# Scores and V products in four 64x64 tiles, two score slots, and signs from ScalarE

**Profile.** The page is one execution under the profiler, slowest core; times in us unless marked ns, Lnnn a source line. Parts: engine busy times, 40 slices in busy tenths (PEclk is TensorE's granted clock), DMA queues, the critical chain, the costliest instruction groups (busy, mean ns, idle before and its releaser), DMA issues.

```text
span 2624.5 us, 35915 instructions; the slowest of 8 cores (2611.9 to 2624.5 us)
## 1 busy us (share of the span) xinstructions
PE 2539.7 (97%) x11068; PEld 1320.8 (50%) x11068; DVE 1769.9 (67%) x2123; ACT 996.9 (38%) x1332; POOL 255.5 (10%) x227
## 2 busy tenths in 40 slices
PE   6998999999999999999999999999999999999999
PEld 2467644337764433377544333487544444444444
DVE  3565753564675279967865889877666887767665
ACT  2453443574353256522611565323413230321311
POOL 0024100004300000043000000241000000000000
PEclk8999999999999999999999999999999999999999
DMA  5434625424443533234265333235162214435124
GB/s 185 146 87 153 208 85 192 137 92 139 149 147 119 182 120 99 94 113 139 90 198 156 117 95 91 73 127 186 52 212 73 105 65 149 134 111 169 65 97 144
DMA packets 96904, 334.17 MB, mean 127 GB/s; under 512 B 14416, under 2 KB 27600, under 8 KB 83920
## 3 DMA queue, kind: packets, MB, share of 16 engines
q1 hardware_dynamic: 84336, 289.98, 34.7%
q0 software_dynamic: 11376, 41.42, 4.5%
q10 hardware_dynamic: 1008, 0.47, 0.1%
HBM read 273.10 MB, written 37.75 MB: 118 GB/s over the span
## 4 chain that ended last, share of the span: by engine, by line
PE 77%; DVE 7%; DVEq 6%; DMA 4%; issue 3%; ACT 2%; SPq 1%; POOL 0%; ACTq 0%; POOLq 0%
PE ps L1631 15%; PE ps L961 12%; PE ps L984 11%; PE ps L1056 9%; PE ps L902 9%; PE ps L934 8%; PE ps L1656 7%; PE ps L923 3%; PE ps L992 2%; DMA wring<-wsl 2%; DVEq L1786 1%; PE ps L948 1%; DVEq L1724 1%; DVE acc_t L1199 1%; DVEq L1291 1%
## 5 line engine op out<-in xcount | busy, mean ns | idle before, releaser
L1411 ACT ACTIVATE P<-ps,consts 128x1024 f32<-128x1024 f32 (+1 forms) x448 | 399.5, 945 | 161.4 <-PE ps L961 131.3
L1631 PE MATMUL ps<-z,gu 128*128 128x512 f16 x2048 | 444.3, 379 | 3.5 <-DVE prod L1781 3.5
L961 PE MATMUL ps<-QA,K 64*128 64x512 f32 (+3 forms) x1984 | 373.7, 498 | 9.7 <-ACT P L1411 9.4
L984 PE MATMUL ps<-P,V 128*64 128x512 f32 (+3 forms) x1984 | 361.0, 488 | 8.5 <-DVE P L1186 6.0
L1631 PEld LDWEIGHTS ps<-z,gu 128*128 128x128 fp8e4 x2048 | 200.1, 98 | 246.7 <-issue 8.3
L1199 DVE TENSOR_TENSOR acc_t<-acc_t,P 128x1024 f32<-128x1024 f32 (+2 forms) x320 | 306.0, 956 | 12.9 <-DVE acc_t L1199 0.9
L902 PE MATMUL ps<-X,wring 128*128 128x512 f32 x640 | 281.6, 599 | 8.8 <-ACT X L1358 8.8
L961 PEld LDWEIGHTS ps<-QA,K 64*128 64x128 f32 x1984 | 168.9, 186 | 223.7 <-issue 212.1
L984 PEld LDWEIGHTS ps<-P,V 128*64 128x64 f32 x1984 | 122.8, 136 | 222.0 <-issue 201.7
L934 PE MATMUL ps<-QA,wring 128*128 128x512 f32 x512 | 221.6, 593 | 0.0
L1056 PE MATMUL ps<-P,acc_t 128*128 128x256 f32 x864 | 203.9, 384 | 11.2 <-POOL acc_t L1495 6.9
(11 more groups left out here) (185 smaller groups left out, 2807.0 us busy)
## 6 DMA issues: line engine op xcount, KB each, us to landing
wring<-wsl SPq DMA_DIRECT2D x80, 1024.0 KB, 6.9
wf<-wgu SPq DMA_DIRECT2D x128, 512.0 KB, 4.1
wf<-wdn SPq DMA_DIRECT2D x64, 512.0 KB, 4.4
gu<-qgu SPq DMA_DIRECT2D x64, 512.0 KB, 3.3
QA<-rot SPq DMA_DIRECT2D x256, 64.0 KB, 2.0
dnw<-qdn SPq DMA_DIRECT2D x16, 1024.0 KB, 4.8
X<-xL SPq DMA_DIRECT2D x16, 512.0 KB, 9.9
xn_scr<-X POOLq DMA_DIRECT2D x16, 512.0 KB, 3.7
```

The lines of the kernel that those rows point to most:

```text
L961: mm = e.matmul(bank(k, u, h)[:, q0:q0 + N], kt, q, start=True, stop=True)
L984: mm = e.matmul(acc_bank(k, i.p % 2)[64 * h:64 * h + 64, q0:q0 + N], v, p_of(k, i)[:, h * TW + q0:h * TW + q0 + N], start=i.opens and x == ...
L1411: e.activation(queries(p_of(k, i), i), queries(slot(k, u), i), AF.Exp, bias=c_[:, 0:1], scale=0.125).then_inc(m["free%d" % slot_of(u)], 1)
L1631: mm = e.matmul(bank(k, u, b), k.gu[:, o:o + 128], z[:, kc * TW:(kc + 1) * TW], start=kc == 0, stop=kc == NC - 1)
```

**Old kernel.**

- time, median of 3 runs: 2623.41 us (2622.37 to 2646.3)
- profiled execution: its span, on the slowest core: 2624.5 us
- spans of the 8 cores in it: 2611.9 to 2624.5 us
- granted TensorE clock, mean, by core: 0.993 to 0.998
- TensorE busy: 2539.7 us (97%)
- TensorE weight load busy: 1320.8 us (50%)
- VectorE busy: 1769.9 us (67%)
- ScalarE busy: 996.9 us (38%)
- GpSimd busy: 255.5 us (10%)
- chain that ended last: PE 77%, DVE 7%, DVEq 6%, DMA 4%, issue 3%, ACT 2%
- scores (line 961): 1984 instructions, busy 373.7 us
- V products (line 984): 1984 instructions, busy 361.0 us
- exponentials (line 1411): 448 instructions, busy 399.5 us

**Task.**

```
xn = layernorm(x)
a  = xn + attn_global(rmsnorm(xn))          # causal, keys 0..i
s  = a  + attn_local(rmsnorm(a))            # i - 255 .. i
wq = clip(round(w / mean|w|), -1, 1) * mean|w|      # ternary weights
g  = silu(down(silu(gate(q(xn))) * up(q(xn))))      # q: 8-bit activations
out = x + s * g
attention: P = exp(q k / 8 - const); out = (P v) / sum(P)
```

**Change tried.** Scores: each product of 64 rows and 128 keys becomes two of 64 rows and 64 keys. V products: each product over 128 keys becomes two over 64 keys; the sums of the lower and of the upper keys of a chunk go to PSUM banks of their own, and the two banks of the upper keys are those that were score slot 2. Scores and denominators inside a step take slots 0 and 1 in turn. At the end of a pair ScalarE copies the upper sum to SBUF, VectorE adds the lower sum to it, and then multiplies by the reciprocal. For the 96 quantized pieces of weights, ScalarE takes the sign of w + threshold (fp8), and VectorE needs one operation, min(w > threshold, sign), where it had two.

```diff
@@ Slots
-        a, u = self.order[self.at % 3], len(self.of)
+        a, u = self.order[self.at % len(self.order)], len(self.of)
@@ events
-            SLOTS.begin((0, 1, 2))
-            for a in range(3):
+            for a in range(2):
                 GROUPS_AHEAD[len(SLOTS.of) + a] = 9 * t + 9
+        HIGH_AHEAD[n] = SLOTS.last[2]
+        SLOTS.begin((0, 1))
...
-            SLOTS.begin((2, 0, 1))
+            SLOTS.begin((2,))
...
+        SLOTS.begin((1, 2, 0))
         for j in range(4):
             yield "wo", n, j, use()
+def pv_bank(k, p, a):
+    return acc_bank(k, p % 2) if a == 0 else k.ps[:, 2048 + (p % 2) * 512:2560 + (p % 2) * 512]
@@ TensorE, scores
-            for h in range(2):
...
-                mm = e.matmul(bank(k, u, h)[:, q0:q0 + N], kt, q, start=True, stop=True)
+            for a in range(2):
+                for h in range(2):
+                    if layer == 0:
+                        o = (i.p % 2) * S + k0 + 64 * a
+                        kt = k.K0[64 * h:64 * h + 64, o:o + 64]
+                    else:
+                        o = (i.p % 2) * 1024 + k0 % 1024 + 64 * a
+                        kt = k.K1[64 * h:64 * h + 64, o:o + 64]
+                    q = k.QA[64 * h:64 * h + 64, i.p * TW + q0:i.p * TW + q0 + N]
+                    mm = e.matmul(bank(k, u, h)[64 * a:64 * a + 64, q0:q0 + N], kt, q, start=True, stop=True)
@@ TensorE, V products
-            for h in range(2):
...
-                v = (k.V0 if layer == 0 else k.V1)[:, o:o + 64]
-                mm = e.matmul(acc_bank(k, i.p % 2)[64 * h:64 * h + 64, q0:q0 + N], v,
-                              p_of(k, i)[:, h * TW + q0:h * TW + q0 + N], start=i.opens and x == 0, stop=i.ends,
-                              skip_group_check=True)
+            for a in range(2):
+                for h in range(2):
...
+                    v = (k.V0 if layer == 0 else k.V1)[64 * a:64 * a + 64, o:o + 64]
+                    mm = e.matmul(pv_bank(k, i.p, a)[64 * h:64 * h + 64, q0:q0 + N], v,
+                                  p_of(k, i)[64 * a:64 * a + 64, h * TW + q0:h * TW + q0 + N],
+                                  start=i.opens and x == 0, stop=i.ends, skip_group_check=True)
@@ TensorE, denominator
+        if slot_of(u) == 2:
+            e.wait_ge(m["ao"], g)
@@ VectorE, end of a pair
+        o = k.QA[:, i.p * TW:(i.p + 1) * TW]
+        e.wait_ge(m["hi"], g + 1)
+        e.tensor_tensor(o, pv_bank(k, i.p, 0), o, ALU.add)
+        e.drain()
         e.wait_ge(m["rec"], g + 1)
-        e.wait_ge(m["pv"], i.i + 1)
-        e.tensor_tensor(k.QA[:, i.p * TW:(i.p + 1) * TW], acc_bank(k, i.p % 2),
-                        k.rec[:, (g % 2) * TW:(g % 2 + 1) * TW], ALU.mult).then_inc(m["ao"], 1)
+        e.tensor_tensor(o, o, k.rec[:, (g % 2) * TW:(g % 2 + 1) * TW], ALU.mult).then_inc(m["ao"], 1)
@@ ScalarE, end of a pair, behind the logarithm and the exponential of the denominator
+        e.wait_ge(m["pv"], i.i + 1)
+        e.activation(k.QA[:, i.p * TW:(i.p + 1) * TW], pv_bank(k, i.p, 1), AF.Copy).then_inc(m["hi"], 1)
@@ VectorE, pieces 96 to 191 of the weights
-            e.tensor_scalar(k.wneg[:, :], wf, k.mw[:, 6 + mat:7 + mat], None, ALU.is_lt)
-            e.drain()
+            e.wait_ge(m["wsg"], i - 95)
             e.scalar_tensor_tensor(k.wq8[:, (i % 2) * 1024:(i % 2) * 1024 + 1024], wf, k.mw[:, 3 + mat:4 + mat],
-                                   k.wneg[:, :], ALU.is_gt, ALU.subtract, saturate=False).then_inc(m["wpd"], 1)
+                                   k.wsgn[:, (i % 2) * 1024:(i % 2) * 1024 + 1024], ALU.is_gt, ALU.min, saturate=False
+                                   ).then_inc(m["wpd"], 1)
@@ ScalarE, pieces 96 to 191 of the weights
+        e.activation(k.wsgn[:, (i % 2) * 1024:(i % 2) * 1024 + 1024], k.wf[:, (i % 2) * 1024:(i % 2) * 1024 + 1024],
+                     AF.Sign, bias=k.mw[:, 3 + mat:4 + mat], saturate=False).then_inc(m["wsg"], 1)
```

More of the change, by code:

```diff
@@ L211, in __init__ @@
         self.of, self.nth, self.ahead, self.count, self.last = [], [], [], [0, 0, 0], [None] * 3
-        self.order, self.at = (0, 1, 2), 0
+        self.order, self.at = (2, 0, 1), 0
     def begin(self, order):
@@ L230 @@
 GROUPS_AHEAD = {}
+HIGH_AHEAD = {}
 P1, P5, P6, P2, P7, P3, P4 = range(7)
@@ L792, in wait_free, with wait_groups @@
     e.wait_ge(k.sem["free%d" % slot_of(u)], SLOTS.nth[u] + 1)
-def wait_groups(e, k, u):
-    G, a = GROUPS_AHEAD[u], slot_of(u)
+def wait_groups(e, k, G, a):
     x = max(g for g in range(G) if g % 3 == a)
@@ L967, in tensor_attention @@
                     e.wait_ge(m["axd"], AUX[("V", n)][0] + 1)
+                    wait_groups(e, k, 9 * t + 9, 2)
                 else:
                     wait_free(e, k, USE[("V", n, 0)])
+                    wait_free(e, k, HIGH_AHEAD[n])
                 e.wait_ge(m["lss"], 5 * n + 3)
@@ L979, in tensor_attention @@
         for x, (k0, q0, N) in enumerate(i.parts):
-            for h in range(2):
-                c = (k0 // 128) * 256 if layer == 0 else ((k0 % 1024) // 128) * 256
-                o = c + 128 * (i.p % 2) + 64 * h
-                v = (k.V0 if layer == 0 else k.V1)[:, o:o + 64]
-                mm = e.matmul(acc_bank(k, i.p % 2)[64 * h:64 * h + 64, q0:q0 + N], v,
-                              p_of(k, i)[:, h * TW + q0:h * TW + q0 + N], start=i.opens and x == 0, stop=i.ends,
-                              skip_group_check=True)
+            for a in range(2):
+                for h in range(2):
+                    c = (k0 // 128) * 256 if layer == 0 else ((k0 % 1024) // 128) * 256
+                    o = c + 128 * (i.p % 2) + 64 * h
+                    v = (k.V0 if layer == 0 else k.V1)[64 * a:64 * a + 64, o:o + 64]
+                    mm = e.matmul(pv_bank(k, i.p, a)[64 * h:64 * h + 64, q0:q0 + N], v,
+                                  p_of(k, i)[64 * a:64 * a + 64, h * TW + q0:h * TW + q0 + N],
+                                  start=i.opens and x == 0, stop=i.ends, skip_group_check=True)
         mm.then_inc(m["pv"], 1)
@@ L1733, in vector_ffn @@
         e.drain()
-        e.tensor_scalar(k.mw[:, 3:6], k.mw[:, 0:3], 0.5, None, ALU.mult)
-        e.tensor_scalar(k.mw[:, 6:9], k.mw[:, 0:3], -0.5, None, ALU.mult)
+        e.tensor_scalar(k.mw[:, 3:6], k.mw[:, 0:3], 0.5, None, ALU.mult).then_inc(m["mws"], 1)
         e.drain()
@@ L1819, in scalar_ffn @@
         e.activation(wf, wf, AF.Abs, accum_out=k.wabs[:, i:i + 1]).then_inc(m["wpd"], 1)
+    if what == "wq" and i >= 96:
+        mat = min((i - 96) // 32, 2)
+        if i == 96:
+            e.wait_ge(m["mws"], 1)
+        e.wait_ge(m["wf%d" % (i % 2)], 16 * (i // 2 + 1))
+        if i >= 98:
+            e.wait_ge(m["wpd"], i - 1)
+        e.activation(k.wsgn[:, (i % 2) * 1024:(i % 2) * 1024 + 1024], k.wf[:, (i % 2) * 1024:(i % 2) * 1024 + 1024],
+                     AF.Sign, bias=k.mw[:, 3 + mat:4 + mat], saturate=False).then_inc(m["wsg"], 1)
     if what in ("qa", "ha"):
@@ L1975, in alloc @@
         k.wf = sb(st, "wf", [128, 2 * 1024])
-        k.wneg = sb(st, "wneg", [128, 1024], BF16)
+        k.wsgn = sb(st, "wsgn", [128, 2 * 1024], F8)
         k.wq8 = sb(st, "wq8", [128, 2 * 1024], F8)
@@ L2006, in tensor_program @@
         if ev[3] in GROUPS_AHEAD:
-            wait_groups(e, k, ev[3])
+            wait_groups(e, k, GROUPS_AHEAD[ev[3]], slot_of(ev[3]))
         if ev[0] in AUX_NAMES and ev[3] is None:
```

**After the run.** Run time went up by 1.2%.

The changed kernel is slower: the ratio of its time to that of the kernel before is 1.0116, with a 95% interval of 1.0088 to 1.0145. Undisturbed executions lie near 2648 us against 2624 us. The profiled execution has a span of 2646.0 us against 2624.5 us.

What follows compares the result with a forecast made beforehand. TensorE was taken to bound the attention steps. The terms -69 + 18 + 8 + 9 + 4 + 3 - 4 gave -31 us, or 2592 us; likeliest 2588 us, range 2545 to 2640 us.

Steps and rivals of the forecast that it cites:

- Changes of shape: TensorE, between score and V groups: 3.78 us stand against 3.50, so 0.28 us a group is lost to changing tile shape.
- Count and price of the groups: TensorE attention groups: 248 groups, with full 128x128 work priced at 1.75 us per 2048 columns.
- its 69: TensorE attention groups: 0.28 us saved in each of 248 groups, 69 us gained if four 64x64 tiles stream side by side.
- 18 us for changes at denominators: TensorE, 64 denominators keeping 128x64 shape: a shape change on both sides, 2 x 0.14 us each, 18 us given back.
- 8 us for narrow passes: TensorE, passes of 128 columns: 0.17 us each already, with twice the instructions to come, 8 us given back.
- 9 us for the local steps: Layer-1 steps: 64 groups gain nothing; 18 us of the 69 lost, less 9 already taken off for 32 denominators.
- the term for ScalarE: ScalarE in layer-1 steps, busy 14.67 of 20 us: one more copy per pair and two slots to free, about 3 us lost.
- VectorE in the local steps: VectorE in layer-1 steps, busy 19.65 of 20 us: gets only the additions, so groups wait some 4 us more.
- 4 us for freed VectorE time elsewhere: VectorE outside layer-1 steps: time freed there gives back some 4 us of gain.
- The way to slower that was named: TensorE four-tile passes of 384, 256 and 128 columns: 0.35 us each, adding 118 us, about 2700 us; chance of slower 0.15.

**Why the prediction was wrong.**

The main cause of the measured outcome is that the two extra banks for the upper V sums were paid for with the third score slot, and that the sums need a copy and an addition at the end of each of the 64 pairs. An attention stretch is here the time from the first score product of a step to its last denominator product, and the times are sums over the eight steps. The stretches took 808.8 us before and 831.7 us in the changed kernel. With two slots alone, and nothing else changed, they took 837.6 us, a loss of 28.8 us. With the copy and the addition alone taken out of the changed kernel they took 804.3 us, another 27.4 us. Against these two, 56 us, stand gains of 25.5 us by the tile shapes (857.2 us with the old shapes put back) and 20.4 us by the signs (852.1 us with the comparisons put back; up to 8 us of that is a lower granted clock, so 12 to 20 us). Each of the four was measured beside another kernel, so they don't add up (28.8 + 27.4 - 25.5 - 20.4 is 10.3 us).

One after the other they do: two slots +28.8 (to 837.6 us), then copy, addition and signs together +19.6 (to 857.2 us), then the shapes -25.5 (to 831.7 us) make the 22.9 us. If the signs give back 12 to 20 us there too, copy and addition cost some 32 to 40 us in the old shapes (an estimate, as no run has them without the signs).

- Changes of shape. The prediction said that 0.28 us a group of two units is lost at the changes of tile shape, and that four 64x64 tiles stream side by side. This held: full groups went from 3.78 to 3.43 us, 0.35 us a group. The Trainium skill, "TensorEngine Tiling (Array Packing)", section Key Properties, says that a change of tiling mode drains TensorE and that changing only the tile does not; the trace agrees, with about 0.17 us for each change.
- Count and price of the groups. The prediction had 248 groups, from 1984 instructions at eight to a group. But units with two narrow chunks have more instructions; there are 448 exponentials, one for each unit, so 224 groups, which takes some 7 us off its 69. Its price for full 128x128 work was a little too high, since 13.98 us is a modelled length: the next product starts 13.81 us after the first of the 64. The two errors work against each other.
- What the shapes are worth. Of its 69 us the prediction took off 18 us for changes at denominators, 8 us for narrow passes and 9 us for the local steps, and 34 us were left; measured were 25.5 us. The busy time of passes of 384 columns and fewer rose by 7 us in all, so the 8 us held. It took the local steps as lost, which is what was seen. The first global step (n = 0), whose pairs too have only two groups, gained nothing either: 67.6 us, and 67.0 us with the old shapes.
- The step that failed is the term for ScalarE, which gains a copy per pair and must free two slots instead of three, for about 3 us. It looked at ScalarE's busy share, 14.67 of 20 us, and saw room. The share doesn't show that logarithm, reciprocal, copy and the next exponential stand in one order between the end of a pair and the next free slot. Missing slot and pair end (with VectorE's addition) cost 28.8 and 27.4 us, not 3 and a few. In the last local step the missing slot lengthened a pair by 0.31 us, in which the scores of the second unit wait for the logarithm to free the denominator's slot; and the copy lengthened it by 0.47 us, by which the next exponential, and the scores behind it, start later. With three slots, where TensorE has another one to fill meanwhile, the same copy cost 0.06 us a pair there, and about 7 us in all steps but n = 1. So in the local steps missing slot and copy make each other dearer; in the others this is likely but not shown, as the run with three slots had the copy and not the addition.
- VectorE in the local steps. The prediction said that the additions would hold it, for 4 us. They are part of the 27.4 us, and not by VectorE's busy time, which in a window of the last local step fell from 19.65 to 18.33 of 20 us, but by its place in a chain. With the copy moved behind the next exponentials, the scores' waits for exponentials fell from 39.6 to 21.6 us, but the V products waited 48.2 us (7.6 us before the move) for VectorE's multiplication at the pair end, behind which they may write their bank again, and the stretches took 878.3 us.
- The signs. The prediction gave 4 us for freed VectorE time elsewhere than in the local steps. It was 12 to 20 us, in n = 4 and n = 6, where the pieces of weights stand among masks and sums: with the comparisons back on VectorE, TensorE's waits of V products for masked values rose from 4.8 to 16.4 us in total.
- The way to slower that was named, an instruction pair at 0.087 us whatever its tile and so passes of 0.35 us, did not come: the scores' passes of 128 columns take 33.5 us in 704 instructions, four to a pass, or 0.19 us a pass, against 0.17 us before. The result came out slower by another way.

**What to carry to other kernels.**

Where a change takes PSUM banks from a ring of slots, price the ring first: follow one turn (product, logarithm, exponential, next product) in the timeline, and see with how little slack the next product starts. In a pair of the last local step it started with none. So of a 0.58 us copy put ahead of the exponential 0.47 us came out at the end of the chain, and a slot taken away added 0.31 us, while TensorE, VectorE and ScalarE all showed idle time. A gain at a place that only the long steps are bound by (0.35 us a group) comes in the long steps only: in steps whose pairs have two groups, 0.1 us at most was seen of it. And moving an operation later in one engine's order helps only if nobody else waits for its output.

**What the runs showed of the hardware.**

Four 64x64 tiles of an fp32 product, each of 512 columns, stream in the time of two 64x128 or 128x64 tiles: the scores of that width are busy for 226.5 us in 1792 instructions, and were for 226.9 us in 896. Sixteen instructions take 1.71 us from start to start, and the loads of four tiles' weights took 0.18 us together and were hidden. A change between tiles of 64 rows and tiles of 128 rows cost about 0.17 us. The Trainium skill, "TensorEngine Tiling (Array Packing)", section Gotcha 1: PSUM Pressure, says that row tiling raises the need for PSUM, since row tiles write to different banks. Here that need was the dear part: two banks, which meant one slot of three, cost 28.8 us, more than the 25.5 us that the shapes brought. No run had both row tiles' sums in one bank.

What stays open: how the 28.8 and 27.4 us split in the steps other than the local ones, how much of the 27.4 us is the addition's, and what four tiles would bring with three slots. The latter wasn't tried: the kernel's PSUM tensor is 4096 fp32 wide in a partition, and three slots of 1024 and four sums of 512 would need 5120.
